# A decoder layer on eight cores: gate and feed-forward in one block with cross attention, the first mixed weight summed by two engines

## What was changed

- The gate and the feed-forward run in one block with cross attention; they share its PSUM banks and identity.
- TensorE's order in the gate changes: three of the four gate products of the first half of the tokens, two transposed tiles of the second half, the fourth product, the other two tiles, all transposes of x2, and then the four products of the second half. ScalarE and VectorE follow that order.
- Of the step from ReLU sums to g, each of four feature tiles is handled as soon as its ReLU is there.
- For block 0, W1's experts 0 to 3 are added by VectorE and 4 to 7 are summed in PSUM by TensorE, with ScalarE's scaled identities as the left side; one VectorE addition joins them. The steps for W2 of block 0 go in between those for W1 of block 1, as they did before.
- The steps for bias b1 go in between the steps of block 0 and block 1, those for b2 into the last round; before, both stood as a piece of their own. The low part of block 0's W1 is made in the round of block 1.
- The five places of the weights are permuted, and five loads, not three, are issued from the cross attention, each at the point where its place is free.

```diff
--- before.py
+++ after.py
@@ -831,10 +831,9 @@
...
-        block = ex.enter_context(nc.Block())
+        hwide_set, g_mm = sem("hwide_set"), sem("g_mm")
...
@@ -1042,9 +1044,15 @@
             sp.wait_ge(pv_mm, BLOCKS)
             sp.wait_ge(xg_mm, TT)
             sp.dma_start(early[1][:, :, :], tw[1]).then_inc(early_in[1], 16)
+            sp.wait_ge(sum_mm, PAIRS * NHALF)
+            sp.wait_ge(last_lo, PARTS + 1)
+            sp.dma_start(early[2][:, :, :], tw[2]).then_inc(early_in[2], 16)
             sp.wait_ge(o_mm, TILES)
             sp.wait_ge(x2t_mm, OT)
-            sp.dma_start(early[2][:, :, :], tw[2]).then_inc(early_in[2], 16)
+            sp.dma_start(early[3][:, :, :], tw[3]).then_inc(early_in[3], 16)
+            sp.wait_ge(x2t_mm, NG * OT)
+            sp.wait_ge(gate_mm, NG * KT)
+            sp.dma_start(early[4][:, :, :], tw[4]).then_inc(early_in[4], 16)
 
@@ -1295,10 +1303,17 @@
             dve.wait_ge(x2_set, TILES)
             moments_set(NG + 1, lambda u: x2_s[TT + u])
             gate_normalised(1)
-            x2_by_feature(0)
             for u in range(TT, TILES):
                 gate_transposed_lo(u)
+            x2_by_feature(0)
             x2_by_feature(1)
+            for t in range(KT):
+                dve.wait_ge(relu_set, KT * (NG - 1) + t + 1)
+                dve.tensor_scalar(hwide[:, t, :], hs[:, 0, t:t + 1].broadcast_to([P, P]), hs[:, 1, t:t + 1], 1.0 / S,
+                                  ALU.add, ALU.mult).then_inc(hwide_set, 1)
+            dve.wait_ge(gate_in, 64)
+            dve.wait_ge(g_mm, 1)
+            dve.tensor_tensor(g_s[:, :], ps_s[0][:, :E], gb2_s[:, :], ALU.add).then_inc(g_set, 1)
@@ -1355,8 +1370,8 @@
                 act.activation(xnt_hi[:, :, u * P:(u + 1) * P], ps_s[u % 2][:, :].rearrange("p (t n) -> p t n", t=KT),
                                ACT.Copy).then_inc(xg_hi_set, 1)
 
-            def relus(g):
-                for t in range(KT):
+            def relus(g, tiles):
+                for t in tiles:
                     act.wait_ge(gate_mm, KT * g + t + 1)
                     wait(act, relu_set, KT * g + t)
                     act.activation(relu[:, :], bank[2 + t % 2][:, :], ACT.Relu, bias=gb1_s[:, t:t + 1],
@@ -1392,10 +1407,13 @@
             for part in range(PARTS):
                 last_attended_hi(LAST, slice(part * P, (part + 1) * P), part + 2)
                 gate_transposed_hi(part)
-            relus(0)
-            for u in range(TT, TILES):
+            relus(0, range(KT - 1))
+            for u in range(TT, TT + 2):
                 gate_transposed_hi(u)
-            relus(1)
+            relus(0, range(KT - 1, KT))
+            for u in range(TT + 2, TILES):
+                gate_transposed_hi(u)
+            relus(1, range(KT))
@@ -1630,16 +1648,26 @@
                 output_final(u)
             pe.wait_ge(raw_set, NHALF)
             pe.wait_ge(inverse_set, PARTS * NHALF)
-            gate_products(0, range(KT))
-            x2_transposes(0)
-            for u in range(TT, TILES):
+            gate_products(0, range(KT - 1))
+            for u in range(TT, TT + 2):
                 gate_transposes(u)
-            gate_products(1, range(2))
-            x2_transposes(1)
-            gate_products(1, range(2, KT))
-
-
...
@@ -1652,24 +1680,26 @@
+    BY_PE = E // 2
+    BY_DVE = E - BY_PE
...
+        scaled = place("f_scaled", 44544, [P, BY_PE, P])
...
+        def summed(f):
+
+            return f and BY_DVE + 1 + E * (f - 1)
@@ -1686,17 +1716,22 @@
 
         @block.vector
         def _(dve):
-            def biases(of, done):
-                for e in range(E):
-                    wait(dve, done, e)
-                    dve.scalar_tensor_tensor(out=of[:, 0, :], in0=of[:, e + 1, :], scalar=g_s[:, e:e + 1],
-                                             in1=of[:, 0, :], op0=ALU.mult, op1=ALU.add).then_inc(done, 1)
+            def bias(of, done, e):
+                wait(dve, done, e)
+                dve.scalar_tensor_tensor(out=of[:, 0, :], in0=of[:, e + 1, :], scalar=g_s[:, e:e + 1],
+                                         in1=of[:, 0, :], op0=ALU.mult, op1=ALU.add).then_inc(done, 1)
 
             def first_expert(f, e):
                 of = tw_s[f % RING][:, :, 0:W1]
-                wait(dve, sum1_set, E * f + e)
+                wait(dve, sum1_set, summed(f) + e)
                 dve.scalar_tensor_tensor(out=of[:, 0, :], in0=of[:, e + 1, :], scalar=g_s[:, e:e + 1],
                                          in1=of[:, 0, :], op0=ALU.mult, op1=ALU.add).then_inc(sum1_set, 1)
+
+            def joined():
+                of = tw_s[0][:, 0, 0:W1]
+                dve.wait_ge(sum1_set, BY_DVE)
+                dve.wait_ge(part_mm, 1)
+                dve.tensor_tensor(of, bank[1][:, :], of, ALU.add).then_inc(sum1_set, 1)
 
             def second_expert(f, e):
                 of = tw_s[f % RING][:, :, W1:]
@@ -1712,29 +1747,25 @@
                 dve.tensor_tensor(w_lo[:, f % SPLIT, :], tw_s[f % RING][:, 0, 0:W1], w_hi[:, f % SPLIT, :].bitcast(F32),
                                   ALU.subtract).then_inc(w_set, 1)
 
-            dve.tensor_reduce(hsum[:, :], hs[:, :, :].rearrange("p h t -> p t h"), AX.X, ALU.add).then_inc(g_set, 1)
             dve.wait_ge(g_set, 1)
-            dve.tensor_scalar(hwide[:, :, :], hsum[:, :].unsqueeze(2).broadcast_to([P, KT, P]), 1.0 / S, None, ALU.mult
-                              ).then_inc(g_set, 1)
-            dve.wait_ge(gate_in, 64)
-            dve.wait_ge(g_mm, 1)
-            dve.tensor_tensor(g_s[:, :], bank[0][:, :E], gb2_s[:, :], ALU.add).then_inc(g_set, 1)
-            dve.wait_ge(g_set, 3)
-            for f in range(FT + 1):
+            dve.wait_ge(tw_in[0], 16)
+            for e in range(BY_DVE):
+                first_expert(0, e)
+                bias(b1_s, b1_set, e)
+            joined()
+            for f in range(1, FT + 1):
                 if f < FT:
                     dve.wait_ge(tw_in[f % RING], 16 * (f // RING) + 16)
                 for e in range(E):
-                    if e == 2 and f > 1:
+                    if e == 2:
                         weights_lo(f - 1)
                     if f < FT:
                         first_expert(f, e)
-                    if f:
-                        second_expert(f - 1, e)
-                if f == 0:
-                    biases(b1_s, b1_set)
-                    weights_lo(0)
-                if f == 1:
-                    biases(b2_s, b2_set)
+                    second_expert(f - 1, e)
+                    if f == 1 and e < BY_PE:
+                        bias(b1_s, b1_set, BY_DVE + e)
+                    if f == FT:
+                        bias(b2_s, b2_set, e)
             dve.wait_ge(b2_set, E)
             for k in range(OT):
                 for h in range(GPB):
@@ -1746,10 +1777,14 @@
         @block.scalar
         def _(act):
             def weights_hi(f):
-                act.wait_ge(sum1_set, E * (f + 1))
+                act.wait_ge(sum1_set, summed(f + 1))
                 wait(act, u_mm, GPB * (f - SPLIT + 1))
                 act.activation(w_hi[:, f % SPLIT, :], tw_s[f % RING][:, 0, 0:W1], ACT.Copy).then_inc(w_hi_set, 1)
 
+            act.wait_ge(g_set, 1)
+            for e in range(BY_PE):
+                act.activation(scaled[:, e, :], ident[:, :], ACT.Copy, scale=g_s[:, BY_DVE + e:BY_DVE + e + 1]
+                               ).then_inc(scaled_set, 1)
             weights_hi(0)
             act.wait_ge(b1_set, E)
             for f in range(FT):
@@ -1786,12 +1821,12 @@
                                       u[f % 2][:, h * GT:(h + 1) * GT], start=f == 0, stop=f == FT - 1)
                 i.then_inc(o_mm, 1)
 
-            pe.wait_ge(g_set, 2)
-            pe.wait_ge(gate_in, 64)
-            for t in range(KT):
-                i = pe.matmul(bank[0][:, :E], hwide[:, t, :], gw2_s[:, t, :], start=t == 0, stop=t == KT - 1)
-            i.then_inc(g_mm, 1)
-            pe.wait_ge(g_set, 3)
+            pe.wait_ge(tw_in[0], 16)
+            for e in range(BY_PE):
+                pe.wait_ge(scaled_set, e + 1)
+                i = pe.matmul(bank[1][:, :], scaled[:, e, :], tw_s[0][:, 1 + BY_DVE + e, 0:W1], start=e == 0,
+                              stop=e == BY_PE - 1)
+            i.then_inc(part_mm, 1)
             for f in range(FT):
                 hidden(f)
                 if f:
@@ -1832,8 +1867,8 @@
...
-    blocks = [place(f"tw{f}", first, list(tw.shape[1:])) for f, first in enumerate((0, 6912, 13824, 20736, 36864))]
-    early_in = [nc.alloc_semaphore(f"early_in{f}") for f in range(3)]
+    blocks = [place(f"tw{f}", first, list(tw.shape[1:])) for f, first in enumerate((0, 6912, 36864, 13824, 20736))]
+    early_in = [nc.alloc_semaphore(f"early_in{f}") for f in range(len(blocks))]
...
+    g_s, g_set = small("g", experts), nc.alloc_semaphore("g_set")
+    with ExitStack() as ex:
+        sems = semaphores(nc, ex, "")
+        block = ex.enter_context(nc.Block())
```

(50 more changed lines are left out.)

## The computation

```python
def _layernorm(x, axis=-1, eps=1e-05):
    m = jnp.mean(x, axis=axis, keepdims=True)
    v = jnp.var(x, axis=axis, keepdims=True)
    return (x - m) / jnp.sqrt(v + eps)

    x = x + _L0_attn_ref(_layernorm(x), ...)       # chunked test-time-training attention
    x = x + _L0_xattn_ref(_layernorm(x), ctx_1024, ctx_1024, mask, ...)   # 16 heads of 32

    def _L0_ffn_ref(hidden_states, gate_w1, gate_b1, gate_w2, gate_b2, W1, b1, W2, b2, TW1, Tb1, TW2, Tb2):
        B, S, H, F, E = (8, 1024, 512, 2048, 8)    # x here is (4, 1024, 512)
        x = hidden_states
        h = jax.nn.relu(jnp.einsum('bsh,oh->bso', x, gate_w1) + gate_b1)
        g = jnp.einsum('bso,eo->bse', h, gate_w2) + gate_b2
        g = g.mean(axis=1)
        mW1 = W1 + jnp.einsum('be,efh->bfh', g, TW1)
        mb1 = b1 + g @ Tb1
        mW2 = W2 + jnp.einsum('be,ehf->bhf', g, TW2)
        mb2 = b2 + g @ Tb2
        u = jax.nn.gelu(jnp.einsum('bsh,bfh->bsf', x, mW1) + mb1[:, None, :])
        out = jnp.einsum('bsf,bhf->bsh', u, mW2) + mb2[:, None, :]
        return out
    x = x + _L0_ffn_ref(_layernorm(x, axis=-1), ...)
    return x
```

## Baseline

| what | value |
|---|---|
| time, median of 3 runs (lowest to highest) | 937.35 us (936.21 to 938.8) |
| the profiled execution's own time | 939.06 us |
| its span (slowest core, core 7) | 937.2 us |
| spans of the 8 cores | 928.1 to 937.2 us |
| PE / DVE / ACT / POOL busy | 843.6 / 600.1 / 336.7 / 308.7 us |
| 735 to 752 us of the span: PE, DVE busy, granted clock, DMA | 14.47, 10.28 us, 0.98, 234 GB/s |
| 752 to 760 us | 8.00, 0.59 us, 0.82, 282 GB/s |
| 760 to 770 us | 6.72, 1.68 us, 0.92, 44 GB/s |
| 770 to 782 us | 3.18, 11.50 us, 0.50, 334 GB/s |
| 782 to 800 us | 12.26, 17.75 us, 0.81, 338 GB/s |
| 800 to 900 us | 100.00, 100.00 us, 1.00, 347 GB/s |
| 920 to 937 us | 11.29, 3.41 us, 0.96, 62 GB/s |
| loads of expert weights issued at | 716.76, 730.73, 747.60 us; 13 more from 767.27 on, one queue |

### Its profile

The page is one execution under the profiler, slowest core; times in us unless marked ns, Lnnn a source line. Parts: engine busy times, 40 slices in busy tenths (PEclk is TensorE's granted clock), DMA queues, the critical chain, the costliest instruction groups (busy, mean ns, idle before and its releaser), DMA issues. The chain is left out here.

```text
span 937.2 us, 15731 instructions; the slowest of 8 cores (928.1 to 937.2 us)
## 1 busy us (share of the span) xinstructions
PE 843.6 (90%) x6228; PEld 515.8 (55%) x6228; DVE 600.1 (64%) x1012; ACT 336.7 (36%) x600; POOL 308.7 (33%) x194
## 2 busy tenths in 40 slices
PE   4999999678888887988999999999999965999997
PEld 3777887455555553434544444444344754676664
DVE  6433300678888861716466877878756629999994
ACT  2232232233333330310156666676764211212211
POOL 3132220444445520420146676666773000000000
PEclk9999999789999999998999999999999986999999
DMA  8111100920000003584270140500303449999941
GB/s 201 63 45 45 45 1 1 247 93 24 26 26 25 25 25 85 182 213 101 82 192 2 33 106 1 129 3 16 123 1 152 171 191 343 344 339 346 348 188 45
DMA packets 30600, 108.47 MB, mean 116 GB/s; under 512 B 7616, under 2 KB 8000, under 8 KB 28480
## 3 DMA queue, kind: packets, MB, share of 16 engines
q1 hardware_dynamic: 30528, 107.47, 36.7%
HBM read 95.53 MB, written 11.67 MB: 114 GB/s over the span
## 5 line engine op out<-in xcount | busy, mean ns | idle before, releaser
L1149 DVE TENSOR_REDUCE c_neg_max<-c_ps_max 128x1 f32<-128x1024 f32 x128 | 150.2, 1216 | 61.2 <-PE c_ps_max L1465 60.7
L1379 ACT ACTIVATE c_pt<-c_ps_s 128x512 f32<-128x512 f32 x256 | 149.9, 597 | 75.9 <-PE c_ps_s L1440 63.9
L1089 POOL TENSOR_TENSOR c_pt_pair<-c_pt 128x2048 f32<-128x2048 f32 x31 | 146.5, 4726 | 54.8 <-ACT c_pt L1379 54.8
L1440 PE MATMUL c_ps_s<-c_qs,c_ks 100*128 100x512 f32 x256 | 108.0, 440 | 2.7 <-ACT c_pt L1379 2.7
L1698 DVE SCALAR_TENSOR_TENSOR tw<-tw,f_g 128x512 f32<-128x512 f32 x128 | 98.6, 771 | 0.3
L1440 PEld LDWEIGHTS c_ps_s<-c_qs,c_ks 100*128 100x128 f32 x256 | 46.3, 189 | 86.4 <-ACT c_pt L1379 80.7
L1465 PE MATMUL c_ps_max<-c_ks,c_qs 98*128 98x512 f32 x256 | 85.2, 421 | 6.9 <-DMA c_qs<-q_hi 3.5
L314 PE MATMUL t_bank<-t_xnt_hi,t_w_hi 128*128 128x512 f32 x192 | 76.7, 400 | 3.6 <-DVE kq L260 2.1
L314 PE MATMUL t_bank<-t_xnt_lo,t_w_hi 128*128 128x512 f32 x192 | 76.1, 396 | 0.0
L314 PE MATMUL t_bank<-t_xnt_hi,t_w_lo 128*128 128x512 f32 x192 | 76.0, 396 | 0.0
L1775 PE MATMUL f_bank<-xnt_hi,f_w_hi 128*128 128x512 f32 x128 | 56.0, 437 | 15.1 <-DVE f_w_lo L1712 15.1
(11 more groups left out here) (221 smaller groups left out, 1459.6 us busy)
## 6 DMA issues: line engine op xcount, KB each, us to landing
tw<-in_tw SPq DMA_DIRECT2D x16, 3456.0 KB, 17.9
t_stage<-in_wqkv SPq DMA_DIRECT2D x12, 512.0 KB, 3.5
c_ks<-k_hi SPq DMA_DIRECT2D x8, 512.0 KB, 8.0
c_qs<-q_hi SPq DMA_DIRECT2D x16, 256.0 KB, 5.3
t_xin<-in_x SPq DMA_DIRECT2D x4, 512.0 KB, 8.4
a_xs<-in_x SPq DMA_DIRECT2D x8, 256.0 KB, 2.7
a_wo_s<-in_wo SPq DMA_DIRECT2D x8, 256.0 KB, 6.7
ahead<-in_ctx_t SPq DMA_DIRECT2D x1, 2048.0 KB, 14.7
```

Of the source, the lines that this page charges most:

```text
L1089: pool.tensor_tensor(pt_pair[:, n % 2, :, :], pt[:, (i - 1) % 4, :, :], pt[:, i % 4, :, :], ALU.add).then_inc(pair_set, 1)
L1149: dve.tensor_reduce(neg_max[:, g % 2, u:u + 1], ps_max[u % 2][:, :, :].rearrange("p t n -> p (t n)"), AX.X, ALU.max, negate=True).then_inc ...
L1379: act.activation(pt[:, i % 4, h, :], ps_s[h % 2][:, :], ACT.Exp, scale=SCALE).then_inc(exp_set, 1)
L1440: pe.matmul(ps_s[h % 2][:, :], ks[t % KSLOTS][0:ROWS, h, kb * P:(kb + 1) * P], qs[t % QSLOTS][0:ROWS, h, half * QH:(half + 1) * QH], start ...
```

## Timing with the edit

Change in run time: -1.1%.

The change made the kernel faster by 1.1%: the ratio to the kernel before is 0.9888 (95% interval 0.9874 to 0.9902), with 937.24 us before and 926.4, 926.9 and 928.9 us after. The profiled execution took 928.91 us; its slowest core, core 0, has a span of 927.2 us, and the cores lie between 916.9 and 927.2 us (before 928.1 to 937.2). The cores reach the first gate product up to 9 us apart, so whole spans compare poorly. Stretches within a core compare well.

The account below looks back on a forecast made before the run. Behind g, TensorE's steady round (5.45 us hidden, 3.43 us output) bounds the kernel, VectorE almost as full. Gains of 4.2, 2.3 and 3.5 us less 1.8 given back make 8.2 us: 929.2 us, range 926.0 to 933.0.

Parts of the forecast that it names:

- the path through the gate: Gate's second half on TensorE: starts near 750 instead of 751.81, ends near 761 instead of 765.3; 4.2 us gained.
- g would come 2.3 us sooner: From last gate product to g: 4.3 us becomes 2.0, piecewise and without the block's end; 2.3 us gained.
- the first two steps: Gate's second half ending earlier, 4.2 us, and g following sooner after the last gate product, 2.3 us.
- the first mixture: Block 0's W1 sum: TensorE's four fp32 products take 5 to 7 us, ending near 774 against 778.7; 1.8 us given back.
- the two low parts of blocks 0 and 1: Distance between these VectorE subtractions: 13.1 us becomes about 9.6, two steps' pairs moved ahead and b2 gone; 3.5 us gained.
- TensorE's round of hidden products and output: Behind g: steady rounds of 5.45 us hidden products and 3.43 us output set the path, VectorE almost as full.
- b2's steps at the end: Ahead of the last low part: they cost VectorE some 0.5 us, inside its slack.
- the loads would be there in time: Weight loads of 10.3 us against rounds of 9.0: eleven in a row end near 894, needed at 898.
- The forecast's strongest case for slower: Last eleven loads stretch to 11.7 us each, last lands near 909, VectorE stands 11 us: 940 us; slower had chance 0.03.

## Looking back

### Why the prediction was right on the direction, and short by two microseconds

The main cause first: the kernel is faster because TensorE's first hidden product of block 1 comes 10 us earlier behind the first gate product (45.3 to 46.9 us, before 55.5 to 56.6), and this is the sum of three pieces taken off the one chain that leads to it. In what follows g is the gate vector that the mixing of the weights needs, a low part is VectorE's subtraction that has to be there before a block's hidden products can end, and the share is the half of block 0's first weight that TensorE sums. Measured by putting each piece back alone, on stretches within a core, they are worth: the new order of products and transposes in the gate 2.8 to 4.4 us; g made piecewise within one block of the program 2.2 to 3.0 us; the two bias pieces spread between other steps 3.2 us. Put back together, these three raised the stretch from the first gate product to the first output addition from 184.9 to 186.4 us to 195.7 to 197.8 us, with 195.1 to 196.1 before the change, and the time ratio from 0.9888 to 1.0023. The fourth piece, the shared sum, is worth 0.2 us on the mean of the cores: with VectorE alone the way from g to block 1's low part was 17.91 us, against 17.10 us shared on five cores and 18.62 on three. The moved loads gain nothing by themselves but are what lets the others count: with the old loads the kernel took 0.9941 (0.9918 to 0.9964) of the time before, about half of the gain.

The prediction was 929.2 us, a gain of 8.2 us, and the ratio puts the time at 926.7 us, a gain of 10.5 (9.2 to 11.8 by its interval). Step by step:

- It held that the path through the gate would shorten by 4.2 us, since the second half's idle gap and the low clock behind it would go. Held on the slowest core and four others, in part on three. Put back, the old order brought an idle stretch of 1.46 us ahead of the second half on all four cores read, and 2.8 us with it; on two of the four the products behind it also stood 0.43 us apart instead of 0.23 for some microseconds, and 4.3 to 4.4 us came back. Before the change five of eight cores had that low clock, with the same gap on all. The Trainium skill, "TensorE: Matmul & The Clock Gate", section "HAM oscillation — how this bites in real kernels", advises to restructure a loop so that TensorE does its products before it waits and keeps its clock; this kernel's trace agrees as far as it goes, with a granted clock of 1.00 over the second half on all eight cores once the gap was filled.
- It held that g would come 2.3 us sooner after the last product by dropping the block's end and working by feature tile. Held, and a little more: counted from the last product's end, as it did, 4.3 us on core 7 became 1.7; over all cores 3.9 to 4.7 us became 1.7, so 2.2 to 3.0 us. Together the first two steps were put at 6.5 us, and from the first gate product to g the mean core needs 6.3 us less (1.87 up to the second half, 4.5 behind it).
- It held that the first mixture would give back 1.8 us, because TensorE's share would end 5 to 7 us after it began, at a clock partly low. This is the term that was mis-sized. From g to the low part of block 0 it took 8.42 us before, and 9.25 us on three cores and 7.74 on five after: 0.8 us given back on three cores, 0.7 gained on five. TensorE's eight instructions took 5.2 us on the former, where the granted clock was 0.71 over them, and 3.7 us on the latter, with 1.00. The forecast had the low clock as a fact for all cores; and even on the low-clock cores the part ended sooner than the middle of its range. It explains 1.0 to 2.5 us of the 2.3 that were missing.
- It held that the two low parts of blocks 0 and 1 would come 3.5 us nearer to each other. Held: 13.11 us became 9.37, 3.7 us. With each bias put back as one piece of eight steps, the pieces cost 2.1 and 2.0 us, and g to block 1's low part took 3.2 us longer.
- It held that behind g TensorE's round of hidden products and output (5.45 and 3.43 us) sets the pace, with VectorE almost as full. This missed for the last rounds, without a price. In the first nine or so rounds of the slowest core TensorE goes at 8.9 us; after that it waits for VectorE's low part and goes at 9.07, before the change as after it. TensorE's late and slow first round of block 1 (7.36 us, 7.56 before, 5.45 in the next ones) is thereby absorbed: VectorE's way from block 1's low part to the last one is 125.9 us before and 126.1 after, whatever TensorE lost ahead. Since both engines moved forward together, the sum stood.
- It held that b2's steps at the end, put at 0.5 us, would lie in slack. Held: they made that same way of VectorE 0.16 us longer, and from the last low part to the first output addition it took 14.34 to 14.38 us before, 14.20 to 14.24 after.
- It held that the loads would be there in time, the last near 894 us and needed at 898. Held, with less room than it thought: no wait for a load is in the trace after, and on core 0 the last load landed at 894.4 us and was first used at 896.4. Over the eight cores that left 0.2 to 2.3 us, where the kernel before had 1.0 to 2.9. It did not say that the old loads would have failed. They did: with the old loads put back VectorE waited in four late rounds, 4.4 us in all on one core. The forecast's strongest case for slower, loads stretched by traffic, is what this run shows in small, by a late start instead of slow loads.

What the prediction left out is a loss at the very end: from the first output addition to the end of the span it took 5.7 to 5.8 us before and at least 6.3 after. With the block's end between gate and feed-forward put back it was 5.75 to 6.12, so this 0.5 us is a price of the single block; why it costs that isn't shown.

Why is the shared sum worth next to nothing? A chain of eight dependent steps on VectorE took 6.26 us. Shared, it is four steps, a wait and a join: on core 0 from the first step at 762.22 to the join's end at 768.73, 6.5 us, and four bias steps fit in. But VectorE alone does eight steps and eight bias steps in 6.5 us too. The sharing shortens work on an engine that then waits for the other one, 2.5 us on a core with a low clock and 1.0 us on one without.

What stays open: why TensorE's clock fell over its share on three cores and not on the other five, whose schedules look alike. The runs say only that it fell on all eight in both kernels with a block's end ahead of it, and on none with the old loads put back, where all stretches up to there are the same. The same holds for the gate's second half before the change, where it fell on five of eight. The stretches make 10.2 us and the loss at the end takes 0.5 or more of them back, against 10.5 by the ratio; that difference lies within the ratio's interval.

### What to carry to other kernels

Follow the one chain to the first product that keeps every engine busy, and shorten it wherever another instruction can be put into a gap: a short step between two dependent steps is nearly free (0.03 us here), the same step in a piece of its own costs its full length (0.27 us). Splitting a sum between two engines pays only if the slower half, at the clock that it will really get after an idle stretch, ends before the other engine would have been done alone. And when a stage with its own stream of loads moves forward, its loads have to move forward by as much, for a stream that is slower per round (10.2 to 10.4 us from landing to landing before the change, against 9.07) turns a lost head start into waits in the last rounds. After this change the smallest room is 0.2 us, so the next microseconds gained ahead of block 0 will need earlier loads again (an estimate from these landings).

### What the runs showed that I had not expected

- A VectorE step of 512 columns that needs the result of the step just ahead of it starts 0.78 us after that one's start (8 steps in 6.26 us); an independent step starts 0.66 or 0.67 us after. The dependent one thus waits 0.12 us, and a bias step of 0.23 us length fits in for 0.03 us. The Trainium skill, "VectorE: DVE Perf Modes", section "The DRAIN you can't avoid", found eight copies as long with a semaphore after each as with one after the last; where the next step waits for that semaphore, as here, the trace differs by this 0.12 us.
- The same eight TensorE instructions took 3.7 us on five cores and 5.2 us on three in one execution, by the granted clock alone (1.00 and 0.71).
- Loads in a row hold their users to their own pace well before the last one: with the old loads the rounds of core 0 stood 10.1 to 10.3 us apart from block 11 (of blocks 0 to 15) on, and this cost 3.5 to 5.6 us on the eight cores where the end of the last load alone had suggested 1 to 2.
